# GpSimd's weight sums begin only after the first two token blocks are projected

## The chip, the cores and the metric

The kernel runs on all 8 cores of one Trainium2 chip. The time is device microseconds of the slowest core, the median of the runs shown. Each core has TensorE (PE in the rows; PEld is its weight load), VectorE (DVE), ScalarE (ACT), GpSimd (POOL) and SyncE (SP), which work on their own and wait for one another by semaphores. SP and GpSimd also issue DMAs; SP's go through queue q1 and GpSimd's through queue q0, onto the same 16 DMA engines of the core.

## The reference

One transformer layer in float32 on x of shape (4, 4096, 1024): x plus causal attention of the normalized x (16 heads of 64), then that plus a feed-forward part of its own normalized value, with weights that are -1, 0 or 1.

```python
x = x + attn(layernorm(x), Wqk, bqk, Wv, bv)
h = silu(tlin(n, w1_w, w1_s)) * tlin(n, w2_w, w2_s)    # n = layernorm(x), 4096 hidden
h = gelu(tlin(h, h1_w, h1_s))                          # 4096 x 4096
h = gelu(tlin(h, h2_w, h2_s))                          # 4096 x 4096
x = x + tlin(h, w3_w, w3_s)                            # tlin: x @ w.T * s
```

## The kernel before

Two cores share a batch element; each makes the keys and values of all 4096 tokens and the queries and the feed-forward part of half of them (2048).

**Projection.** The 4096 tokens come in 8 blocks of 512. A block is 24 groups of matmuls: 8 of kind K (128 rows of keys), 8 of kind V (a quarter of the tokens by half of the heads) and 8 of kind Q. Blocks 0 to 6 go K, V, Q and the last one K, Q, V. So the groups are numbered n = 0 to 191, group 47 is the last Q group of block 1, and the semaphore `s_fmm` counts finished groups: it stands at 48 when two blocks are projected. TensorE writes the groups into three PSUM banks in turn (`pf`). ScalarE copies a K or Q group out into one of six buffers `kst` (L1961), VectorE then squares it (`ksq`, L1613), TensorE adds up the squares (`pn`, L1458, from which a bound for the softmax is made), and SP stores `kst` to `k_sp` or `q_sp` in HBM. The next user of a `kst` buffer waits for that store. VectorE copies a V group into `vst` (L1678), and when the eighth one is there SP stores all of `vst`, 1040 KB, to `v_sp` in one DMA (L1253). It stands in SP's queue right ahead of the stores of the block's eight Q groups. Since there are six `kst` buffers, ScalarE's copies of the seventh and eighth Q group wait for the stores of the first and the second.

VectorE also makes the layer norm of the coming blocks: statistics, and per block one small instruction `nb` (L1596, 128x4) with two inputs in SBUF. In block 2 it makes `m` (L1631) and `msx` (L1635), from which TensorE makes a bound (L1462) that it waits for in line. L1739 makes a product of scales once, in block 1.

From group 54 on, the steps of attention are woven in between the groups, and later between those of the feed-forward part, by a table of slots.

**Feed-forward.** Four blocks of 512 tokens follow (the first one's w1/w2 products start with L1519). The two 4096x4096 layers (L1500) are multiplied in seven products of quarter matrices in place of eight, so sums of the weights' quarters are needed. GpSimd makes them.

**GpSimd's program.** It first casts 24 pieces of Wqk and Wv to bf16 (L1331). Then follow 72 jobs of weight sums. A job loads 512 KB of fp8 weights (`qin<-hq`, L1357 for the first job and L1363 for the others, one job ahead), makes four sums (L1368, L1369, L1371, L1373) and stores 512 KB (`hc<-qsum`, L1375). The jobs depend on no result of the projection; what ties them to the rest is that SP's loads of `hc` wait for their stores, and that from the 35th job on (`FIRST_Q = 34`) each job is followed by sums of the operands (`pair_sums`, L1338 to L1343), which wait for VectorE's results in the feed-forward part. TensorE's first 4096x4096 layer waits for those.

Of the kernel before, what the change touches and what calls it, by code (L numbers as in the profile page):

```python
# [845 lines left out]
def _build_ternary():  # L846
# [34 lines left out]
    def sem(name):  # L881
        return es.enter_context(nc.semaphore("s_" + name))
# [125 lines left out]
    s_fmm = sem("fmm")  # L1008
# [69 lines left out]
    def qjob(j):  # L1078

        if j < 64:  # L1080
            layer, o, half = j // 32, j % 32 // 2, j % 2
            return (hq[layer][o, :, :, half * 8:half * 8 + 8, :].rearrange("p a k o -> p a (k o)"),
                    hc[layer][o, :, :, half * 8:half * 8 + 8, :].rearrange("p a k o -> p a (k o)"))
        k = 2 * (j - 64)
        return (yq[:, :, k:k + 2, :].rearrange("p a k o -> p a (k o)"),
                yc[:, :, k:k + 2, :].rearrange("p a k o -> p a (k o)"))

    def slot(m, k):
        return 2 + 16 * m + k
# [231 lines left out]
    def gpsimd_prog(g):  # L1321
        def stage_dst(j):
            if j < 8:
                return wqk_bf[:, :, 1024 + j * 128:1024 + (j + 1) * 128]
            if j < 16:
                return wv_bf[:, :, (j - 8) * 128:(j - 7) * 128]
            return wqk_bf[:, :, (j - 16) * 128:(j - 15) * 128]

        for j in range(24):
            g.wait_ge(s_stg[j % 8], 16 * (j // 8 + 1))  # L1330
            g.tensor_copy(stage_dst(j), stg[j % 8][:]).then_inc(s_cast, 1)  # L1331
        ps = [0]

        def pair_sums(opnd, k):

            x11, x21, x22, t1, t2, t3, t4 = (opnd[:, slot(m, k), :] for m in range(7))
            x12 = opnd[:, 112 + k % 2, :]
            g.tensor_tensor(t1, x12, x11, ALU.subtract).then_inc(s_ps, 1)  # L1338
            g.tensor_tensor(t3, x22, x12, ALU.subtract)
            g.wait_ge(s_ps, ps[0] + 1)  # L1340
            g.tensor_tensor(t2, x22, t1, ALU.subtract).then_inc(s_ps, 1)
            g.wait_ge(s_ps, ps[0] + 2)
            g.tensor_tensor(t4, t2, x21, ALU.subtract).then_inc(s_cmb, 1)  # L1343
            ps[0] += 2

        def after_job(j):

            if FIRST_Q <= j < FIRST_Q + 8:
                for k in (2 * (j - FIRST_Q), 2 * (j - FIRST_Q) + 1):
                    g.wait_ge(s_fd, GA + 4 * k + 4)  # L1350
                    pair_sums(T0, k)
            P = j - FIRST_Q - 8
            if 0 <= P < 32:
                g.wait_ge(s_gel, 2 * P + 2)
                pair_sums(T[1 - P // 16], P % 16)

        g.dma_start(out=qin[0][:], in_=qjob(0)[0]).then_inc(s_qin[0], 16)  # L1357
        for j in range(N_QJOB):
            p = j % 2
            if j + 1 < N_QJOB:  # L1360
                if j >= 1:
                    g.wait_ge(s_qsum, j)
                g.dma_start(out=qin[1 - p][:], in_=qjob(j + 1)[0]).then_inc(s_qin[1 - p], 16)  # L1363
            g.wait_ge(s_qin[p], 16 * (j // 2 + 1))
            if j >= 2:
                g.wait_ge(s_qout[p], 16 * (j // 2))
            q, w = qsum[p], qin[p]
            g.tensor_tensor(q[:, 0, :], w[:, 2, :], w[:, 3, :], ALU.add, saturate=False).then_inc(s_qs, 1)  # L1368
            g.tensor_tensor(q[:, 2, :], w[:, 0, :], w[:, 2, :], ALU.subtract, saturate=False)  # L1369
            g.wait_ge(s_qs, 2 * j + 1)  # L1370
            g.tensor_tensor(q[:, 1, :], q[:, 0, :], w[:, 0, :], ALU.subtract, saturate=False).then_inc(s_qs, 1)  # L1371
            g.wait_ge(s_qs, 2 * j + 2)
            g.tensor_tensor(q[:, 3, :], w[:, 1, :], q[:, 1, :], ALU.subtract, saturate=False).then_inc(s_qsum, 1)  # L1373
            g.wait_ge(s_qsum, j + 1)
            g.dma_start(out=qjob(j)[1], in_=qsum[p][:]).then_inc(s_qout[p], 16)  # L1375
            after_job(j)
        for j in range(N_QJOB, FIRST_Q + 40):
            after_job(j)
        for i in range(2):
            g.wait_ge(s_qout[i], 16 * 36)  # L1380
# [649 lines left out]
    with nc.Block() as blk:  # L2030
        blk.sync(sync_prog)
        blk.gpsimd(gpsimd_prog)
        blk.tensor(tensor_prog)
        blk.vector(vector_prog)
        blk.scalar(scalar_prog)
# [111 lines left out]
```

## Time and profile before

| what | value |
|---|---|
| runs shown, median (lowest to highest) | 3134.06 us (3114.45 to 3134.76), 3 runs |
| profiled execution's own time | 3116.28 us |
| its span on the slowest core, core 0 | 3114.7 us |
| spans of all cores | 3086.3 to 3114.7 us |
| granted TensorE clock, all cores | 0.980 to 0.983 of full |
| busy on core 0 | PE 94%, PEld 67%, ACT 39%, DVE 37%, POOL 27% |
| PE busy from 0 to 600 us, per 100 us | 49, 73, 84, 83, 75, 85 us |

The table says that TensorE is busy nearly all of the span but not in its first 600 us, which is the projection. Rows are cut from one profiled execution; times in them count from the span's start.

### The profile page before, as it was taken

What the parts mean: (1) busy time and instruction counts of PE and PEld (TensorE: products, weight loads), DVE (VectorE), ACT (ScalarE), POOL (GpSimd) and SP (SyncE); (2) the same over time, 40 slices, a digit from 0 to 9 for tenths busy, and PEclk for the clock granted to TensorE, in tenths of its full rate; (3) what the DMA queues carried; (4) which work ended last, traced back from release to release, by engine and by line L of the source; (5) the groups of instructions that cost most, each with busy time, mean ns of one, the idle gap of its engine ahead of it and who ended that gap; (6) DMA issues with size and microseconds to landing.
All of it is one profiled execution on the core that took longest, in us unless ns stands there. A gap on an engine that the chain in (4) does not pass through costs nothing.

```text
span 3114.7 us, 68167 instructions; the slowest of 8 cores (3086.3 to 3114.7 us)
## 1 busy us (share of the span) xinstructions
PE 2927.4 (94%) x25218; PEld 2082.3 (67%) x25218; DVE 1162.7 (37%) x2888; ACT 1219.3 (39%) x1223; POOL 827.6 (27%) x652
## 2 busy tenths in 40 slices
PE   4778878899999999999999999999999999999999
PEld 1434434358878874488888844588878854788885
DVE  3444434332222235433333354333323355433334
ACT  2234432334444423455555515466656612111110
POOL 2789980687878840000000000000000000000000
PEclk8989999999999999999999999999999999999999
DMA  9878764558888984366656663366555563455555
GB/s 250 185 199 216 213 155 92 151 160 230 236 216 233 224 256 137 94 153 157 157 151 160 161 211 107 105 155 154 154 143 157 137 198 105 127 151 151 152 152 178
DMA packets 331776, 523.70 MB, mean 168 GB/s; under 512 B 31552, under 2 KB 142400, under 8 KB 331456
## 3 DMA queue, kind: packets, MB, share of 16 engines
q1 hardware_dynamic: 310720, 443.83, 54.0%
q0 software_dynamic: 20736, 75.51, 7.8%
q8 instruction: 212, 3.47, 0.5%
q14 instruction: 108, 0.88, 0.1%
HBM read 443.59 MB, written 75.63 MB: 167 GB/s over the span
## 4 chain that ended last, share of the span: by engine, by line
PE 87%; DMA 4%; DVE 2%; SPq 2%; issue 2%; ACT 1%; POOL 1%; DVEq 0%; ACTq 0%; POOLq 0%
PE pf L1500 50%; PE pf L1519 14%; PE pf L1556 5%; PE psc L1427 5%; PE pav L1400 4%; PE pf L1481 4%; PE pf L1486 3%; DMA q_sp<-kst 3%; SPq L1176 1%; DMA ring<-yc 1%; PE pt L1448 1%; ACT kst L1961 1%; PE pn L1458 0%; PE psc L1422 0%; DVE xs L1663 0%
## 5 line engine op out<-in xcount | busy, mean ns | idle before, releaser
L1500 PE MATMUL pf<-opnd,ring 128*128 128x256 bf16 x14336 | 1611.4, 273 | 8.2 <-POOL opnd L1343 6.4
L1500 PEld LDWEIGHTS pf<-opnd,ring 128*128 128x128 fp8e4 x14336 | 1386.3, 98 | 252.4 <-issue 92.1
L1912 ACT ACTIVATE ptb<-psc,mb 128x2048 bf16<-128x2048 f32 x192 | 377.6, 1967 | 306.2 <-PE psc L1427 305.2
L1519 PE MATMUL pf<-xn_fm,ring 128*128 128x512 bf16 x2048 | 456.8, 381 | 9.1 <-DMA ring<-w 9.1
L1519 PEld LDWEIGHTS pf<-xn_fm,ring 128*128 128x128 fp8e4 x2048 | 195.4, 98 | 262.1 <-issue 37.9
L1917 ACT ACTIVATE ptb<-psc,mb 128x1024 bf16<-128x1024 f32 (+3 forms) x256 | 192.6, 790 | 243.6 <-PE psc L1427 242.2
L1400 PE MATMUL pav<-vb,ptb 128*128 128x65 bf16 x4352 | 192.1, 194 | 32.0 <-DVE xs L1663 25.9
L1400 PEld LDWEIGHTS pav<-vb,ptb 128*128 128x128 bf16 x4352 | 178.0, 98 | 65.0 <-issue 45.2
L1486 PE MATMUL pf<-xn_fm,wqk_bf 128*128 128x256 bf16 (+1 forms) x1024 | 208.8, 352 | 1.1 <-DVE xn_fm L1602 1.1
L1990 ACT ACTIVATE opnd<-cc,c_sh 128x512 bf16<-128x512 f32 x128 | 92.4, 722 | 294.6 <-DVE cc L1820 293.5
L1556 PE MATMUL pf<-ring,opnd 128*128 128x512 fp8e4 x896 | 198.5, 381 | 7.2 <-DMA ring<-yc 6.0
L2010 ACT ACTIVATE th<-pf,s1h 128x512 f32<-128x512 f32 x128 | 87.9, 687 | 271.1 <-PE pf L1519 271.1
L1427 PE MATMUL psc<-qb,kb 64*128 64x512 bf16 (+3 forms) x1280 | 179.9, 351 | 7.2 <-ACT ptb L1912 7.2
L1556 PEld LDWEIGHTS pf<-ring,opnd 128*128 128x128 bf16 x896 | 87.3, 98 | 111.6 <-issue 11.8
L1961 ACT ACTIVATE kst<-pf,bqk_c 128x256 bf16<-128x256 f32 (+1 forms) x128 | 73.7, 579 | 221.9 <-PE pf L1486 163.4
L1486 PEld LDWEIGHTS pf<-xn_fm,wqk_bf 128*128 128x128 bf16 x1024 | 99.5, 103 | 82.1 <-issue 34.8
L1368 POOL TENSOR_TENSOR qsum<-qin 128x1024 fp8e4<-128x1024 fp8e4 x72 | 145.4, 2020 | 21.8 <-DMA qin<-hq 20.9
L1613 DVE SCALAR_TENSOR_TENSOR ksq<-pf,bqk_c,kst 128x256 bf16<-128x256 f32 (+1 forms) x128 | 78.3, 615 | 192.4 <-ACT kst L1961 189.9
L1373 POOL TENSOR_TENSOR qsum<-qin,qsum 128x1024 fp8e4<-128x1024 fp8e4 x72 | 144.4, 2005 | 10.3
L1776 DVE SCALAR_TENSOR_TENSOR th<-th,pf 128x512 f32<-128x512 f32 x128 | 88.0, 688 | 154.9 <-ACT th L2010 154.0
L1369 POOL TENSOR_TENSOR qsum<-qin 128x1024 fp8e4<-128x1024 fp8e4 x72 | 145.0, 2015 | 0.0
L1371 POOL TENSOR_TENSOR qsum<-qsum,qin 128x1024 fp8e4<-128x1024 fp8e4 x72 | 144.5, 2007 | 0.0
(88 smaller groups left out, 2116.3 us busy)
## 6 DMA issues: line engine op xcount, KB each, us to landing
ring<-hc SPq DMA_DIRECT2D x512, 256.0 KB, 4.0
ring<-hq SPq DMA_DIRECT2D x384, 256.0 KB, 3.9
qin<-hq POOLq DMA_DIRECT2D x64, 512.0 KB, 7.4
hc<-qsum POOLq DMA_DIRECT2D x64, 512.0 KB, 5.9
ring<-w SPq DMA_DIRECT2D x128, 256.0 KB, 2.8
xbuf<-x_kv SPq DMA_DIRECT2D x32, 512.0 KB, 8.5
ring<-yc SPq DMA_DIRECT2D x64, 256.0 KB, 4.2
ring<-yq SPq DMA_DIRECT2D x48, 256.0 KB, 3.8
```

Of the source, the lines that this page charges most:

```text
L1368: g.tensor_tensor(q[:, 0, :], w[:, 2, :], w[:, 3, :], ALU.add, saturate=False).then_inc(s_qs, 1)
L1369: g.tensor_tensor(q[:, 2, :], w[:, 0, :], w[:, 2, :], ALU.subtract, saturate=False)
L1371: g.tensor_tensor(q[:, 1, :], q[:, 0, :], w[:, 0, :], ALU.subtract, saturate=False).then_inc(s_qs, 1)
L1373: g.tensor_tensor(q[:, 3, :], w[:, 1, :], q[:, 1, :], ALU.subtract, saturate=False).then_inc(s_qsum, 1)
L1400: ins = g.matmul(pav[:, t * 65:t * 65 + 65], buf[:, c0:c0 + 128], vb[H % 2][:, 2 * pr + e, :], start=(pr == 0 and e == 0 and t == 0), stop ...
L1427: ins = g.matmul(psc[:, c0 + e * 512 + off:c0 + e * 512 + 512], kb[H % 2][e * 64:e * 64 + 64, pr * 128:(pr + 1) * 128], qb[H % 2][e * 64:e ...
L1486: ins = g.matmul(pf[n % 3][:, 0:w], wqk_bf[:, ic, col0:col0 + 128], xn[:, ic, 0:w], start=(ic == 0), stop=(ic == 7))
L1500: ins = g.matmul(pf[n % 3][:, 0:256], ring[r % NS][:, k * 128:(k + 1) * 128], opnd[:, slot(m, k), :], start=(k == 0), stop=(k == 15))
L1519: ins = g.matmul(pf[n % 3][:], ring[r % NS][:, (j * 8 + ic) * 128:(j * 8 + ic + 1) * 128], xn_fm0[:, ic, :], start=(ic == 0), stop=(ic == 7))
L1556: ins = g.matmul(pf[n % 3][:], T0[:, slot(m, k), tp * 128:tp * 128 + 128], ring[r % NS][:, (k % 4) * 512:(k % 4) * 512 + 512], start=(k == ...
L1912: g.activation(buf[:], psc[:], AF.Exp, scale=0.125, bias=bias).then_inc(s_exp, 1)
L1917: ins = g.activation(buf[:, ui * 1024:ui * 1024 + 1024].rearrange("p (e q) -> p e q", e=2)[:, :, off:512], psc[:, c0:c0 + 1024].rearrange( ...
```

## The change

One wait is put ahead of GpSimd's first job: it waits until `s_fmm` stands at 48, that is until TensorE has finished group 47. What follows in GpSimd's program is the same as before in the same order; the other engines' programs are untouched. (The lines behind it are numbered two higher.)

```diff
@@ gpsimd_prog, behind after_job and ahead of the first job @@
+
+        g.wait_ge(s_fmm, 48)
         g.dma_start(out=qin[0][:], in_=qjob(0)[0]).then_inc(s_qin[0], 16)
         for j in range(N_QJOB):
             p = j % 2
```

On GpSimd, between the last casts and the first job, the built program has this before:

```order
L1331 CAST wqk_bf<-stg 128x8x128 [waits s_stg6]
L1331 CAST wqk_bf<-stg 128x8x128 [waits s_stg7]
L1357 DMA qin<-hq 128x4x1024
L1363 DMA qin<-hq 128x4x1024
L1368 TENSOR_TENSOR qsum<-qin 128x1024 [waits s_qin0]
```

and this now:

```order
L1331 CAST wqk_bf<-stg 128x8x128 [waits s_stg6]
L1331 CAST wqk_bf<-stg 128x8x128 [waits s_stg7]
L1359 DMA qin<-hq 128x4x1024 [waits s_fmm]
L1365 DMA qin<-hq 128x4x1024
L1370 TENSOR_TENSOR qsum<-qin 128x1024 [waits s_qin0]
```

No instruction has moved; the first load, and with it all that GpSimd does later, stands behind a wait that it did not have.

## Rows read from the trace of the kernel before

**Rows 1.** Spans of the cores (the slowest and the fastest)
```profile
core 0: 3114.7 us, clock 0.980
...
core 7: 3086.3 us, clock 0.983
```

**Rows 2.** Chain that ended last, core 0, 0 to 700 us: start, us, what
```profile
143.32 17.48 DMA q_sp<-kst
...
480.39 11.49 DMA q_sp<-kst
```

**Rows 3.** Timeline of TensorE, core 0: start, us, instructions, [idle before <-releaser]
```profile
104.24 0.37 PE L1458 MATMUL pn<-ksq,ohm 128*128 128x256 bf16 x1 [7.87 <-DVE ksq L1613]
...
115.25 0.38 PE L1458 MATMUL pn<-ksq,ohm 128*128 128x512 bf16 x1 [2.28 <-DVE ksq L1613]
...
150.55 1.03 PE L1486 MATMUL pf<-xn_fm,wqk_bf 128*128 128x256 bf16 x8
162.22 0.37 PE L1458 MATMUL pn<-ksq,ohm 128*128 128x256 bf16 x1 [10.63 <-DVE ksq L1613]
...
180.32 0.21 PE L1462 MATMUL pav<-msx,ones 16*128 16x64 bf16 x1 [5.75 <-DVE msx L1635]
...
233.21 0.37 PE L1458 MATMUL pn<-ksq,ohm 128*128 128x256 bf16 x1 [4.47 <-DVE ksq L1613]
...
427.48 0.37 PE L1458 MATMUL pn<-ksq,ohm 128*128 128x256 bf16 x1 [7.45 <-DVE ksq L1613]
...
493.30 0.37 PE L1458 MATMUL pn<-ksq,ohm 128*128 128x256 bf16 x1 [4.11 <-DVE ksq L1613]
...
555.24 9.75 PE L1519 MATMUL pf<-xn_fm,ring 128*128 128x512 bf16 x32 [9.13 <-DMA ring<-w]
```

**Rows 4.** Timeline of GpSimd, core 0
```profile
86.78 0.92 POOL L1357 DMA_DIRECT2D qin<-hq  x1
...
96.21 2.00 POOL L1368 TENSOR_TENSOR qsum<-qin 128x1024 fp8e4<-128x1024 fp8e4 x1 [7.74 <-DMA qin<-hq]
...
463.03 0.75 POOL L1375 DMA_DIRECT2D hc<-qsum  x1 [0.57 <-POOL qsum L1373]
566.09 0.66 POOL L1338 TENSOR_TENSOR opnd<-opnd 128x256 bf16<-128x256 bf16 x1 [102.31 <-DVE opnd L1783]
```

**Rows 5.** DMA in 87:104, core 0: queue: packets, MB, share of 16 engines
```profile
q0 software_dynamic: 288, 1.05, 22.7%
```

**Rows 6.** DMA in 141:162, core 0; the last: issues, KB, us to landing
```profile
q0 software_dynamic: 249, 0.95, 21.5%
...
v_sp<-vst SPq DMA_DIRECT2D x1, 1040.0 KB, 18.2
```

**Rows 7.** DMA in 478:494, core 0
```profile
v_sp<-vst SPq DMA_DIRECT2D x1, 1040.0 KB, 12.6
```

**Rows 8.** Timeline of VectorE, core 0
```profile
110.45 1.82 DVE L1596 SCALAR_TENSOR_TENSOR nb<-mv,rstd 128x4 f32<-128x4 f32 x1
...
112.44 2.00 DVE L1739 TENSOR_TENSOR s<-s1h,c_s 128x32 f32<-128x32 f32 x1
...
168.35 1.65 DVE L1596 SCALAR_TENSOR_TENSOR nb<-mv,rstd 128x4 f32<-128x4 f32 x1
...
173.97 6.21 DVE L1635 TENSOR_TENSOR msx<-msm,eye 16x64 bf16<-16x64 f32 x1
```

**Rows 9.** Line L1596 on core 0, 0 to 560 us: durations, ns min/median/max
```profile
L1596 DVE SCALAR_TENSOR_TENSOR nb<-mv,rstd x9: 161/1497/6133, 16.5 to 529.2; 128x4 f32<-128x4 f32 x9
```

**Rows 10.** Timeline of VectorE, core 1
```profile
169.36 0.38 DVE L1635 TENSOR_TENSOR msx<-msm,eye 16x64 bf16<-16x64 f32 x1
```

**Rows 11.** Timelines of TensorE and of GpSimd, core 7
```profile
522.31 9.61 PE L1519 MATMUL pf<-xn_fm,ring 128*128 128x512 bf16 x32 [9.21 <-DMA ring<-w]
...
533.02 0.66 POOL L1338 TENSOR_TENSOR opnd<-opnd 128x256 bf16<-128x256 bf16 x1 [74.36 <-DVE opnd L1783]
```

## The prediction

> **What bounds the kernel now.** First the spans of the cores: 3114.7 us on core 0, 3086.3 us on core 7 [rows 1]. Then, on both, the first matmul of the feed-forward part: it starts at 555.24 us on core 0 [rows 3] and at 522.31 us on core 7 [rows 11]. From there to the end core 0 takes 3114.7 - 555.24 = 2559.5 us and core 7 takes 3086.3 - 522.31 = 2564.0 us. So the cores differ only in the projection, and a microsecond won or lost there arrives at the end. The change acts in the projection alone.
>
> The chain of waits names the stalls there: at the end of a block it goes through "DMA q_sp<-kst" for 11 to 17 us [rows 2]. The timeline of TensorE shows what that costs: 7.87 us idle behind block 0, 10.63 behind block 1, 4.47 behind block 2, 7.45 behind block 5, 4.11 behind block 6 [rows 3]. The mechanism is in the code: the 1040 KB of `vst` go into SP's queue right ahead of the Q stores, the seventh Q copy waits for the first Q store, and TensorE waits for the square of that copy. So a stall is as long as the store of `vst` takes beyond the time of the Q groups. That store took 18.2 us in block 1 [rows 6] and 12.6 us in block 6 [rows 7].
>
> GpSimd's jobs are the second party. The first load is issued at 86.78 us, the first sum starts at 96.21 us, the store of the 35th job is issued at 463.03 us, and then GpSimd waits 102.31 us for the feed-forward part [rows 4]. So the jobs stand beside the stalls of blocks 0 to 5 and not beside that of block 6. A pace follows: (463.8 - 96.2) / 35 = 10.5 us a job.
>
> The third view is VectorE's timeline. `nb` took 0.161 us at the shortest and 6.133 us at the longest among nine of the same shape [rows 9]; on core 0 it took 1.82 us in block 1 and 1.65 us in block 2, L1739 took 2.00 us and `msx` 6.21 us [rows 8], while `msx` took 0.38 us on core 1 [rows 10]. All are small instructions with their inputs in SBUF; 2.00 us is just what one of GpSimd's sums takes [rows 4], and 6.21 us is three of them and the fraction ahead. These are waits for GpSimd. Cores 0, 3, 4 and 6 have the 6.21 us, and the other four 0.38 us. Behind that `msx` TensorE idles 5.75 us [rows 3].
>
> **What the change moves.** The wait ends with group 47. On core 0 its matmuls start at 150.55 us and take 1.03 us [rows 3], so at 151.6 us; with what is won ahead of it (A and B, 5.8 us), at 145.8 us. GpSimd starts 145.8 - 86.8 = 59 us later than before. No instruction is added or taken out, and only the first load and what follows on GpSimd moves; its queue holds nothing else in this stretch. I work out the terms for core 0.
>
> A. The stall behind block 0, 7.87 us, loses its two loads. They took 22.7% of the 16 DMA engines in the 17 us from 87 to 104 us [rows 5], 3.9 us. Bounds: nothing (the store of `vst` may be limited by itself, and loads of x are in that queue as well) and 7.87. I take 3.5 us, just under the share. Gain 3.5.
>
> B. In block 1, `nb` and L1739 go from 1.82 + 2.00 us to some 0.2 us each, since GpSimd does nothing then. TensorE's idle time behind them is 2.28 us [rows 3]. Bounds 0 and 2.28; I take all of it, as the row's cause is named. Gain 2.3.
>
> C. The stall behind block 1, 10.63 us. GpSimd's queue took 21.5% of 21 us there, 4.5 us [rows 6]. The nearest row without any job is block 6 of the same core, 4.11 us [rows 3], with the store of `vst` at 12.6 us [rows 7]; that would gain 6.5 us. But the new wait ends at the start of this stall, not behind it: TensorE is idle from the end of group 47 on, so 1 MB of first loads still meets the tail of the store. Bounds 2 (as in A, with two loads in it) and 10.6; I take 6.5, as the store should nearly be through by then. Gain 6.5.
>
> D. In block 2 `nb`, `m` and `msx` meet GpSimd's first job in a new phase. Before, `nb` comes 168.35 - 162.22 = 6.1 us after TensorE resumes, and the first sum starts 96.21 - 86.78 = 9.4 us after the first load's issue [rows 3, 4, 8]. With a stall of 4 us, `nb` now comes some 10 us behind group 47, and the first sum 9.4 us behind it: they meet. `msx` comes 5.6 us after `nb`. Either may wait for anything between 0.2 and 6.2 us. The middle of that, 3.1, is 1.5 more than `nb` has here and 3.1 less than `msx`. Bounds: a gain of 5.75 (TensorE's idle time behind `msx`) and a loss of 4.5 (`nb` at 6.1 where it had 1.65, `msx` as now). I take the middle's sum, a gain of 1.5.
>
> E. What comes late. The 35 jobs end near 463 + 59 = 522 us in place of 463, so block 6's store of `vst` gets the company that it did not have. On this core the stalls with jobs beside them in blocks 2 and 5 are 4.47 and 7.45 us [rows 3], 6.0 on the mean, against 4.11: a loss of 1.9, and some more because loads of x follow there. I take a loss of 3; bounds 0.4 and 4. Blocks 3 to 5 keep their jobs; their waits on VectorE are drawn anew, and I count them at nothing.
>
> Sum: -3.5 - 2.3 - 6.5 - 1.5 + 3.0 = -10.8 us. The profiled execution would go from 3116.28 to 3105.5 us. It stands at the lower of the runs shown, where the median, 3134.06 us, stands 18 us above it; nothing in one trace tells what these 18 us are. I take the sum from the median: 3134.06 - 10.8 = 3123.
>
> **A rule beside term D.** `msx` waited 6.21 us, the length of three sums on end [rows 8]. The Trainium skill, "SBUF — State Buffer", section "Who interferes with whom", says that a VectorE instruction with two inputs in SBUF and a GpSimd instruction that reads SBUF exclude each other, and that whoever comes first holds the ports "for the whole instruction". Read so, no wait should be longer than one sum, 2.0 us; `msx` would gain at least 6.2 - 2.0 = 4.2 us and `nb` lose at most 0.35, D would gain 3.8 in place of 1.5, and the sum would be -13 us, 3121 us. The row speaks against it by its 6.21 us: VectorE did not get in between the first and the third sum.
>
> **The rivals.**
>
> R1, larger gain: the slow cores lose all that sets them apart. If A is 7.9, C 10.6 and D 5.75 with B as above and E at its least, the sum is -26 us, 3108 us; the fastest core's span, 28.4 us under the slowest [rows 1], shows that this is within reach. For it: 0.38 us for `msx` is what half of the cores have. Against it: the stall of block 6 is 4.11 us with no job near.
>
> R2, nothing won: what is taken from block 1 comes back. The two first loads sit in block 1's stall as they sat in block 0's, so C is 2 or 3; GpSimd starts at the same place of the program on every core, so all eight may meet `nb` and `msx` at their worst (D +4.5); block 6 costs 4. With A at 2 and B at 2 the sum is -2 - 2 - 2.5 + 4.5 + 4 = +2 us, 3136 us; at A and B nothing, +6. For it: the near coincidence in D. Against it: 18.2 us for the store of `vst` against 12.6.
>
> R3, slower: the jobs come too late. The mechanism is GpSimd's own lead: it waits 102.31 us on core 0 [rows 4] and 74.36 us on core 7 [rows 11], and this lead shrinks by the start's 59 us and by what the projection gains. Some 32 us are left on core 0 and about 10 on core 7, which may itself come 28 us late before it is the slowest. From there on each microsecond is paid in full, as TensorE's first large layer waits for GpSimd's sums. It decides when the 35 jobs take 32 us longer than now, 11.4 us a job in place of 10.5. At 12 us a job they are 52 us late in all, 20 beyond the lead, less the 10.8 won: 3143 us; at 12.5 us a job, 3161 us. Against it: the jobs have their worst company now, in blocks 0 to 5, and keep 10.5 us.
>
> R4, that the wait is passed at once and nothing changes, I rule out: at 86.78 us TensorE has not begun the second block (its stall ends at 104.24 us).
>
> **Chances.** The forecast has 0.56, R1 0.18, R2 0.21, R3 0.05. The bounds of all terms give -28 to about +6 us for the forecast and R1 and R2 together; from the median that is 3106 to 3140. The runs shown spread by 20 us, so the median of the changed kernel may also come from the lower ones (3114.45 - 10.8 = 3104). The range is 3099 to 3141. About 1% of the time, 31 us, is what a measurement of this kernel can tell from no change. Faster by that takes R1's far end or the lower runs with a gain above 12 us: 0.13. Slower takes R3: 0.04. The rest, 0.83, is the same within 1%.
>
> **What would show it.** In the changed kernel's profile GpSimd's first load stands near 146 us, its first sum near 155, and its wait for the feed-forward part has shrunk from 102 to some 30 us on core 0 (A to E as a whole: the first feed-forward matmul near 544 us). The stall behind block 0 is some 4.4 us, that behind block 1 some 4, that behind block 6 some 6 to 7. `nb` and L1739 in block 1 take 0.2 us on every core. `nb` and `msx` in block 2 say which way D went. From the first feed-forward matmul to the end it still takes 2560 to 2564 us. The prediction is wrong if the stalls of blocks 0 and 1 stay at 8 to 10 us without any job beside them (then the store of `vst` limits itself), or if GpSimd no longer waits ahead of its first operand sums.

## The result and the profile after

The changed kernel took 3146.73 us (median of 20 runs, from 3124.17), the kernel before, run beside it on the same chips, 3125.46 us (20 runs, from 3107.85). Both medians hold runs in which a die showed a lower clock; the ratio leaves those out: 1.0061, interval 1.0041 to 1.0082. The change costs 0.6%, some 19 us. The forecast was a gain of 10.8 us, to 3123, and the range ended at 3141. The profiled execution went from 3116.28 to 3132.58 us, and that is the loss to explain.

The spans of the changed kernel, as in [rows 1] (cores 2, 3, 5 and 6 are left out: 3129.8, 3115.9, 3114.4, 3103.9):

```profile
core 0: 3111.4 us, clock 0.980
core 1: 3126.2 us, clock 0.976
...
core 4: 3131.0 us, clock 0.977
...
core 7: 3086.3 us, clock 0.984
```

Core 0, the slowest before, is not slower now. Core 4 is slowest; it had 3106.3 us before. So the rows of after are core 4's. First TensorE's timeline, which answers to [rows 3] (line numbers behind the new wait have moved by 2):

```profile
102.23 0.37 PE L1460 MATMUL pn<-ksq,ohm 128*128 128x256 bf16 x1 [5.68 <-DVE ksq L1615]
...
160.26 0.37 PE L1460 MATMUL pn<-ksq,ohm 128*128 128x256 bf16 x1 [13.00 <-DVE ksq L1615]
...
177.30 0.21 PE L1464 MATMUL pav<-msx,ones 16*128 16x64 bf16 x1 [5.76 <-DVE msx L1637]
...
236.38 0.37 PE L1460 MATMUL pn<-ksq,ohm 128*128 128x256 bf16 x1 [10.60 <-DVE ksq L1615]
...
441.10 0.37 PE L1460 MATMUL pn<-ksq,ohm 128*128 128x256 bf16 x1 [13.07 <-DVE ksq L1615]
...
503.89 0.37 PE L1460 MATMUL pn<-ksq,ohm 128*128 128x256 bf16 x1 [7.57 <-DVE ksq L1615]
...
564.41 8.86 PE L1521 MATMUL pf<-xn_fm,ring 128*128 128x512 bf16 x32 [9.34 <-DMA ring<-w]
```

The stall behind block 0 shrank, to 5.68 us. Those behind blocks 1, 2, 5 and 6 are 13.00, 10.60, 13.07 and 7.57 us. The first feed-forward matmul stands at 564.41 us. Over the eight cores it moved from 537.9 to 552.4 us on the mean, and from 555.2 to 565.4 on the slowest; from there to the end it still takes 2557 to 2568 us. All of the loss lies in the projection.

GpSimd on core 4, which answers to [rows 4], and VectorE, which answers to [rows 8]:

```profile
147.96 0.93 POOL L1359 DMA_DIRECT2D qin<-hq  x1 [61.43 <-PE pf L1488]
...
161.03 2.00 POOL L1370 TENSOR_TENSOR qsum<-qin 128x1024 fp8e4<-128x1024 fp8e4 x1 [11.39 <-DMA qin<-hq]
...
171.15 2.02 POOL L1370 TENSOR_TENSOR qsum<-qin 128x1024 fp8e4<-128x1024 fp8e4 x1
173.11 2.01 POOL L1371 TENSOR_TENSOR qsum<-qin 128x1024 fp8e4<-128x1024 fp8e4 x1
175.07 2.00 POOL L1373 TENSOR_TENSOR qsum<-qsum,qin 128x1024 fp8e4<-128x1024 fp8e4 x1
177.21 2.01 POOL L1375 TENSOR_TENSOR qsum<-qin,qsum 128x1024 fp8e4<-128x1024 fp8e4 x1
...
574.36 0.66 POOL L1338 TENSOR_TENSOR opnd<-opnd 128x256 bf16<-128x256 bf16 x1 [38.22 <-DVE opnd L1785]
```
```profile
108.44 0.16 DVE L1598 SCALAR_TENSOR_TENSOR nb<-mv,rstd 128x4 f32<-128x4 f32 x1
108.77 0.19 DVE L1741 TENSOR_TENSOR s<-s1h,c_s 128x32 f32<-128x32 f32 x1
...
166.39 0.58 DVE L1598 SCALAR_TENSOR_TENSOR nb<-mv,rstd 128x4 f32<-128x4 f32 x1
...
170.94 6.22 DVE L1637 TENSOR_TENSOR msx<-msm,eye 16x64 bf16<-16x64 f32 x1
```

GpSimd starts where the forecast had it, waits 38.22 us for the feed-forward part (23.19 on core 0, 31.29 on core 7), and leaves block 1's `nb` and L1741 at 0.16 and 0.19 us. But `msx` waits through three sums, 171.15 to 177.07 us, and gets its turn in the 0.14 us before the fourth, which needs the third's result. That is so on seven of the eight cores (6.22 us on six, 5.89 on core 6); before it was on four. Only core 7 has 0.39 us.

The stall behind block 1 is the surprise. Here is the DMA view of core 4 from 138 us on; each number of the first line is the rate in one slice of 0.525 us:

```profile
GB/s 0 145 290 90 70 69 66 81 65 77 77 70 72 63 69 61 68 72 75 74 79 38 66 48 47 34 50 49 54 53 54 72 73 94 160 204 191 187 189 290
...
q0 software_dynamic: 120, 0.48, 10.9%
...
v_sp<-vst SPq DMA_DIRECT2D x1, 1040.0 KB, 20.8
```

GpSimd's first load is issued at 147.96 us, and half of the 20.8 us had passed by then, most of it at some 70 GB/s. So no job held the store in this first half. The same view for core 7, the fastest, from 129.5 us on, where the store took 14.4 us:

```profile
GB/s 0 12 286 294 290 157 174 134 117 77 62 75 76 75 72 72 80 85 74 97 96 114 109 97 137 129 141 120 140 70 140 211 267 303 296 209 102 32 16 0
...
v_sp<-vst SPq DMA_DIRECT2D x1, 1040.0 KB, 14.4
```

Here the rate is 290 GB/s for some 1.5 us, falls to 117 to 174, and stands at 62 to 85 from 134 us on. Core 6 had issued its own store of `vst` at 132.31 us. The issue rows in SP's timeline of block 1, first core 4, then core 5, then core 6, then core 7:

```profile
137.80 0.38 SPq L1253 DMA_DIRECT2D v_sp<-vst  x1
...
137.70 0.38 SPq L1253 DMA_DIRECT2D v_sp<-vst  x1
...
132.31 0.38 SPq L1253 DMA_DIRECT2D v_sp<-vst  x1
...
129.57 0.38 SPq L1253 DMA_DIRECT2D v_sp<-vst  x1
```

Cores 4 and 5 issue theirs 0.1 us apart, and both are slow from the start. Each core's times count from its own first instruction; nothing in the trace ties two cores' clocks together, and that they agree is borne out only by how well the falls of the rate fit.

**The theories.** (Their letters are not those of the prediction's terms.)

- P, the partner theory: the store of `vst` slows down while the neighbour core of the pair (2k, 2k+1) stores its own. Before, `msx` took 6.2 us from just one core of each pair, and partners were 13 to 16 us out of step in block 2. Now GpSimd starts at the same place of the program on all cores, `msx` takes 6.2 us from both partners in three of the four pairs, and their stores meet.
- L, the lock theory: the time goes to VectorE's waits for GpSimd alone, `msx` above all.
- S: the store limits itself, whatever runs beside it.
- The crowd theory: all eight cores share one limit.
- The delay theory: the stores only need more time between them.

### The profile page after: what moved, and what is told of

The parts are those of the page before. It is cut to its first block, busy times and chain, and to the rows that moved or that the text cites. A ratio compares the mean times of both kernels' runs of the same rounds, so it can differ in the third digit from the quotient of the medians.

```text
span 3131.0 us, 68168 instructions; the slowest of 8 cores (3086.3 to 3131.0 us)
## 1 busy us (share of the span) xinstructions
PE 2925.8 (93%) x25218; PEld 2081.5 (66%) x25218; DVE 1152.0 (37%) x2888; ACT 1219.4 (39%) x1223; POOL 827.7 (26%) x652
## 4 chain that ended last, share of the span: by engine, by line
PE 85%; DMA 6%; SPq 2%; DVE 2%; issue 2%; ACT 2%; POOL 1%; DVEq 0%; ACTq 0%; POOLq 0%
PE pf L1502 50%; PE pf L1521 13%; PE pf L1558 6%; PE psc L1429 5%; PE pav L1402 4%; DMA q_sp<-kst 3%; PE pf L1483 3%; PE pf L1488 3%; SPq L1176 1%; DMA ring<-yc 1%; DMA qb<-q_sp 1%; PE pt L1450 1%; ACT kst L1963 1%; PE psc L1424 0%; DVE xs L1665 0%
```

## The experiments

**Delay the odd cores.** TensorE of cores 1, 3, 5 and 7 makes 64 matmuls more than the others, some 14 us, ahead of block 1; the product is not used. (Lines behind the new loop are numbered four higher.)

```diff
             if part == "K" and c == 0:
                 g.wait_ge(s_trdv, 4 * (i + 1))
+            if (i, part, c) == (1, "K", 0):
+                with g.Fori(0, 1 + (g.partition_id() & 1) * 16):
+                    for _ in range(4):
+                        g.matmul(pav[:, 0:512], ident[:], xn[:, 0, :], start=True, stop=True)
```

> The changed kernel, and on the odd cores TensorE makes 64 more matmuls of 128x512 (some 14 us) ahead of block 1; the even cores make 4. Theory P (the two cores of a pair, 2k and 2k+1, slow down each other's store of vst when these overlap): with the partner 14 us behind, the even cores' stores no longer overlap from block 1 on; their stalls behind blocks 2, 5 and 6 fall from 8 to 12 us to 4 to 6 us, and their first feed-forward matmul comes 10 to 20 us earlier than in the changed kernel (550, 565, 564, 541 us), at about 530 to 550; the odd cores come only 0 to 8 us later than in the changed kernel although they are delayed by 14. Theory L (the partner does not matter; the loss is the wait of msx and the jobs beside block 6): the even cores stay at 541 to 565 us, the odd cores come 14 us later, at 539 to 572.

Measured: 3108.87 us, slowest span 3107.3; first feed-forward matmul 528.3 us on the mean, 542.9 on the slowest. All cores are earlier than in the changed kernel by 24 us on the mean, those that do nothing but lose their neighbour (555.3 to 524.3) and those that were held back by 14 us too (549.5 to 532.4). Both are more than expected. Core 4's DMA view from 132.7 us on, and GpSimd's first load there:

```profile
GB/s 0 19 296 291 289 187 181 177 137 109 130 159 170 220 197 89 127 0 0 0 125 125 117 273 289 351 336 312 321 190 159 77 111 8 0 31 45 55 66 105
...
v_sp<-vst SPq DMA_DIRECT2D x1, 1040.0 KB, 8.8
```
```profile
142.88 0.93 POOL L1359 DMA_DIRECT2D qin<-hq  x1 [59.11 <-PE pf L1492]
```

The same store of the same core takes 8.8 us in place of 20.8. In neither kernel does a job run beside its first 8.8 us (here the first load comes 1.3 us behind the landing), so S falls. What jobs add while the partner is out of step is read further down, from the kernel before with the same delay.

**msm in PSUM, in the changed kernel.** `msx` then has one input outside SBUF.

```diff
-    msm = [sb(f"msm{i}", [16, 4], F32) for i in range(2)]
+    msm = [pav[0:16, 300 + 4 * i:304 + 4 * i] for i in range(2)]
```

> The changed kernel with the square roots behind msx written to PSUM, so that msx reads one input from SBUF and one from PSUM and no longer waits for GpSimd. Both theories: msx takes 0.2 to 0.4 us on all cores in place of 6.2 on seven. Theory L: the lock was the loss; the first feed-forward matmul comes on the mean at 530 us or earlier (538 before, less A and B), and the kernel is 8 to 15 us faster than the one before. Theory P: all cores lose the wait together, so partners stay in step and their stores of vst go on overlapping; the stalls behind blocks 2, 5 and 6 stay at 8 to 12 us, the mean is 540 to 547 us, and the kernel is within 5 us of the one before or slower.

Measured: 3125.32 us, ratio to the kernel before 1.0002, interval 0.9961 to 1.0043; first feed-forward matmul 545.2 us on the mean, 556.6 on the slowest. On core 4 `msx` is

```profile
163.92 0.20 DVE L1637 TENSOR_TENSOR msx<-pav,eye 16x64 bf16<-16x64 f32 x1
```

and the stores of block 1 still last 13.4 to 18.0 us. So the lock's 6 us are real: without them 7.2 of the 14.5 us come back on the mean. The rest stays, and with it stores that meet; that these are all of the rest is not shown. L alone falls. The Trainium skill, "SBUF — State Buffer", section "Who interferes with whom", says that a VectorE instruction with at most one input in SBUF, outside the two-port modes, does not contend with GpSimd; 6.22 against 0.20 us agrees.

**The same in the kernel before.**

> The kernel before with msx read from PSUM in the same way. Theory P: the wait of msx on one core of each pair was what set the partners 12 us apart; without it more of them stay in step, stores of vst overlap in blocks 2 to 6 with landings of 17 to 22 us and stalls of 8 to 12 us, and the slowest core is no faster than before, 3105 to 3125 us. Theory L: four cores gain 6 to 10 us and nothing is lost, the slowest core ends at 3095 to 3105 us.

Measured: 3116.40 us in the profiled execution, slowest span 3114.8 where before had 3114.7; first feed-forward matmul 537.1 us on the mean, 549.7 on the slowest. Four cores lose a wait of 6.2 us and the mean gains 0.8: partners that stood 13 to 16 us apart in block 2 now stand 1 to 11 us apart, and some meet (stores up to 21.8 us in block 2, 21.2 in block 5). What was a loss for one core was what kept it away from its neighbour.

**The store of vst behind its block's last Q group.** It no longer stands ahead of the Q stores in SP's queue.

```diff
-            elif c == 7:
-                g.wait_ge(s_fd, n + 1)
+            if c == 7 and part == ("Q" if i + 1 < NSEQ else "V"):
+                g.wait_ge(s_fd, PROJ_AT[(i, "V", 7)] + 1)
```

> The changed kernel with the store of vst issued behind the block's eight Q stores in place of ahead of them. If the stalls behind the blocks are the Q stores' wait for that store, as all theories have it, they go, whatever the store takes: the idle time behind blocks 0 to 6 falls from 3 to 13 us each to under 2 us, less what comes back where the next block's V copies wait for vst (0 to 5 us). Gain 30 to 45 us in the slowest core, 3085 to 3100 us. By theory P the stores still overlap and land in 16 to 22 us, which no longer costs. If the stall were due to something else (GpSimd's lock, the squares), it would stay.

Measured: 3119.59 us in the profiled execution, first feed-forward matmul 532.4 us on the mean, 20 less than in the changed kernel, not the gain expected. The stores still last 15 to 19 us in block 1; the queue of Q is free of them, but something else now stands behind them. TensorE on core 2:

```profile
165.03 0.37 PE L1424 MATMUL psc<-mnb,identb 128*128 128x128 bf16 x2 [11.16 <-DMA qb<-q_sp]
```

**Delay by pairs.** The same 64 matmuls, on cores 2, 3, 6 and 7 (`(g.partition_id() >> 1) & 1` in place of `g.partition_id() & 1`).

> The changed kernel, with the same 64 matmuls (some 14 us) ahead of the second block, but on cores 2, 3, 6 and 7: as many cores are out of step as with the odd cores delayed, but the two of each pair stay in step. Partner theory: nothing is won; the stores of vst in block 1 last 14 to 20 us on all cores as in the changed kernel, the first feed-forward matmul comes near 550 us (mean) on cores 0, 1, 4, 5 and 553 to 567 on the delayed four, the slowest near 570 and the span 3130 to 3145. Crowd theory (all eight cores share one limit, so any four out of step are enough): stores of 7 to 11 us in block 1, first feed-forward matmul 528 on the mean and 543 on the slowest, span near 3107, as with the odd cores delayed.

Measured: 3140.30 us, slowest span 3138.8; first feed-forward matmul 550.3 us on the mean, 567.0 on the slowest. Core 0, whose partner is 0.2 us away, from 139 us on:

```profile
GB/s 0 25 298 293 128 86 84 98 75 82 82 91 75 85 88 79 68 81 92 80 82 116 107 52 72 84 106 96 149 82 189 121 129 195 218 265 367 222 217 170
...
v_sp<-vst SPq DMA_DIRECT2D x1, 1040.0 KB, 18.2
```

As many cores are out of step with others as in the first experiment, and next to nothing is won against the changed kernel (550.3 against 552.4 us on the mean, one profile each). That rules out the crowd theory. On the delayed four the expectation was partly missed: their stores took 9.6 to 13.0 us, as these partners happened to stand 5.5 and 4.6 us apart.

**Delay all.** The loop with 17 passes on every core.

> The changed kernel, with the 64 matmuls on all eight cores: everybody is delayed by some 14 us and nobody is out of step. Partner theory: stores of 14 to 20 us in block 1, first feed-forward matmul near 552 + 14 = 566 us on the mean at most, 560 at least (some of the delay lets stores drain), slowest 570 to 580, span 3135 to 3147. Delay theory (the second block only needs more time behind the first one's store): stores under 11 us in block 1, and all cores like the delayed ones of the kernel with odd cores delayed, 532 us on the mean, span near 3107.

Measured: 3139.88 us, slowest span 3138.3; first feed-forward matmul 552.3 us on the mean, 570.7 on the slowest; stores in block 1 of 13.1 to 17.8 us. The delay theory falls. The mean came out 8 us lower than expected: in three of the four pairs partners stood 10 to 13 us apart in block 2 (why was not traced), and only pair 2 and 3, 0.8 us apart, had stores of 20.8 and 19.7 us; it is the slowest pair. The table puts these together: for each pair how far apart the two stores of `vst` are issued, and how long they take to land, both in us.

| kernel, block | cores 0, 1 | 2, 3 | 4, 5 | 6, 7 |
|---|---|---|---|---|
| before, 1 | 2.1: 18.2, 15.3 | 3.2: 14.7, 17.1 | 3.4: 17.2, 13.8 | 9.3: 13.9, 13.4 |
| before, 2 | 13.5: 16.2, 15.5 | 12.9: 14.6, 16.4 | 14.5: 16.1, 15.2 | 16.3: 15.3, 15.4 |
| changed, 1 | 1.2: 19.5, 16.1 | 0.6: 19.9, 18.9 | 0.1: 20.8, 19.1 | 2.7: 18.2, 14.4 |
| changed, 2 | 1.7: 20.5, 19.7 | 1.2: 22.4, 21.4 | 1.1: 22.4, 22.5 | 14.9: 16.5, 15.6 |
| by pairs, 1 | 0.2: 18.2, 17.7 | 5.5: 9.6, 12.9 | 1.2: 17.8, 15.5 | 4.6: 11.0, 13.0 |
| all, 1 | 1.2: 17.7, 14.5 | 0.5: 17.8, 15.9 | 1.6: 17.0, 13.1 | 0.9: 17.7, 14.1 |
| all, 2 | 13.1: 14.6, 13.4 | 0.8: 20.8, 19.7 | 12.0: 15.0, 12.6 | 10.4: 15.3, 11.8 |
| odd cores, again, 1 | 15.1: 8.7, 10.0 | 9.7: 8.5, 11.0 | 13.9: 8.7, 11.0 | 14.7: 9.0, 10.4 |

The partner is not all that counts: in block 2 of the kernel before stores take some 15 us at 13 to 16 us apart. There 1.0 to 1.4 MB of GpSimd's transfers lie within each store; in the last row of the table there is none. What these cost in block 2 was not tested by itself.

**The odd cores' delay, timed.**

> The kernel with odd cores delayed once more, now timed. Partner theory: first feed-forward matmul 528 us on the mean and 543 on the slowest, so 3109 us again, 0.4 to 0.7% under the kernel before. If the single time of 3109 was chance, it comes out within 0.3% of the kernel before.

Measured: 3111.88 us, ratio to the kernel before 0.9995, interval 0.996 to 1.003; first feed-forward matmul 529.6 us on the mean, 550.5 on the slowest. The profile repeats, but the time is that of before, not under it: odd cores carry the delay, and the slowest of eight counts.

**The same delay in the kernel before.**

> The kernel before with the odd cores delayed by the same 64 matmuls. Partner theory: its block 1 alone had partners in step (stores of 13 to 18 us, stalls of 6 to 10.6 us), so only that stall shrinks, to 2 to 5 us: first feed-forward matmul 530 to 538 us on the mean, 540 to 550 on the slowest, span 3100 to 3110. What the change itself is worth once partners are out of step is the distance to the changed kernel with odd cores delayed (528): the predicted gain of A, B and C would be 6 to 12 us, and if the jobs beside the stalls cost nothing, 0 to 3 us.

Measured: first feed-forward matmul 542.7 us on the mean, 558.7 on the slowest, later than expected. Cores 6 and 7 were slowed by something else: from 100 to 200 us their granted clock was 0.75, that of the others 0.86 to 0.96. Without these two it is 539.3 us on the mean and 554.9 on the slowest, still later than expected. The stores in block 1 do shrink, on cores 0 to 5 to 9.9 to 13.1 us. They do so with 0.5 to 0.7 MB of GpSimd's transfers within each; without any, in the two profiles of the changed kernel with odd cores delayed, it is 8.5 to 11.0 us. So jobs beside the store cost some 1.5 us on the mean, where the partner's store costs some 9. But the delayed cores also meet GpSimd's sums. VectorE on core 5, in block 1, and TensorE behind it:

```profile
125.71 6.41 DVE L1600 SCALAR_TENSOR_TENSOR nb<-mv,rstd 128x4 f32<-128x4 f32 x1
...
132.29 2.00 DVE L1743 TENSOR_TENSOR s<-s1h,c_s 128x32 f32<-128x32 f32 x1
```
```profile
135.09 0.58 PE L1458 MATMUL pn<-ksq,ohm 128*128 128x512 bf16 x1 [7.32 <-DVE ksq L1617]
```

The profiled execution took 3138.99 us, but cores 4 and 5 also needed 2585 and 2583 us behind the first feed-forward matmul, where the other six needed 2556 to 2565, so only the stretches of the projection are used here, and of cores 0 to 5 alone. With partners out of step on both sides, this is what the change does to the time from one store of `vst` to the next (mean of these six cores; two profiles of the changed kernel with odd cores delayed):

| from block to block | before, odd cores delayed | changed, odd cores delayed |
|---|---|---|
| 0 to 1 | 63.8 | 55.2 and 58.1 |
| 1 to 2 | 65.1 | 54.4 and 53.9 |
| 2 to 3 | 64.1 | 60.3 and 60.6 |
| 3 to 6, three steps | 191.4 | 192.4 and 192.4 |
| 6 to 7 | 60.8 | 69.0 and 70.4 |
| first feed-forward matmul | 539.3 | 527.3 and 530.8 |

So the change gains 8 to 12 us where partners are out of step; on cores 0, 2 and 4, which carry no delay, it is 526.1 against 519.5 and 519.6 (single profiles, whose cores scatter by 10 us). The sum is near the forecast, and its parts are not. In the step from block 1 to 2, against the second profile: the stall behind block 1 goes from 3.8 to 1.8 us; TensorE's waits for `ksq`, that stall among them, from 7.6 to 4.3; its wait for `msx`, 5.8 us on five of the six cores, to nothing; its busy time from 49.4 to 46.4, for the same matmuls. The windows of that step on core 4, first before, then changed, both with odd cores delayed, show the last of these in the granted clock, 0.87 against 1.00 (us, then busy time of TensorE, weight loads, VectorE, ScalarE and GpSimd, granted clock, DMA share, GB/s):

```profile
136.30:203.30 67.00, 50.56 (x292) 25.39 (x295) 33.67 (x54) 23.93 (x33) 60.39 (x40) 0.87 0.82 195
```
```profile
139.30:190.40 51.10, 44.67 (x294) 23.70 (x298) 25.64 (x54) 24.03 (x33) 35.84 (x23) 1.00 0.81 207
```

That no `msx` meets GpSimd in the delayed changed kernel is a phase that this delay happens to give.

**Towards a faster version.** Odd cores delayed and `msm` in PSUM:

> Two edits of the changed kernel at once: the odd cores delayed by 64 matmuls, and msm kept in PSUM, so that msx no longer waits for GpSimd. Partner theory: the delayed cores gave 528 to 530 us for the first feed-forward matmul on the mean and 543 to 550 on the slowest; msx gives back up to 6 us on the cores where it still waited, so 523 to 527 on the mean, 535 to 545 on the slowest, span 3095 to 3108, 0.2 to 0.8% under the kernel before. If msx in PSUM brings partners back into step (it took the same 6 us from all cores, so the 14 us between partners should stay), stores of vst above 14 us show it and it is no faster than with the delay alone.

Measured: ratio to the kernel before 0.9974, interval 0.9927 to 1.0022; first feed-forward matmul 529.7 us on the mean, later than expected, 543.0 on the slowest. It is no faster on the mean than the delay alone: with that delay `msx` no longer met GpSimd in block 2, and there was little to give back.

The same with the store of `vst` behind the Q groups:

> The same two edits, and the store of vst issued behind its block's last Q group in place of ahead of the Q stores. Partner theory: with partners out of step that store is 6 to 8 us long and its stall 1 to 4 us a block, so moving it can win at most some 12 us more, unless the wait for the loads of q at the start of the first attention step, 11 us where vst was issued late without a delay, takes it back: first feed-forward matmul 515 to 530 us on the mean, span 3090 to 3110.

Measured: 3117.27 us in the fastest run, first feed-forward matmul 530.7 us on the mean, 543.9 on the slowest, over the range given. Stalls behind the stores were 1 to 4 us on the mean already, and moving them gave nothing.

Half the delay, 32 matmuls, some 7 us (`* 8` in place of `* 16`), first without and then with `msm` in PSUM:

> The changed kernel with the odd cores delayed by half as much, 32 matmuls (some 7 us). Partner theory: a store of vst alone lasted 6 to 7 us in block 1, so 7 us between partners are just enough there: stores of 8 to 11 us, first feed-forward matmul near 520 us on even cores and 527 to 535 on odd ones (the delay is 7 us in place of 14), span 3093 to 3103, 0.2 to 0.5% under the kernel before. But msx takes up to 6 us from either partner from block 2 on: where it takes them from the even one, the two fall into step again, stores of 15 us and more come back in blocks 2 to 6, and such a pair is as late as in the changed kernel (540 to 560).

Measured: ratio 0.9977, interval 0.9947 to 1.0006; 532.1 us on the mean, 543.2 on the slowest. The 6 to 7 us that the expectation gives for a store alone is too low: in block 1 it took 8.5 to 9.5 us on the even cores with the longer delay. One pair, 2 and 3, met in block 1 (14.4 and 16.8 us). The 7 us saved on odd cores did not show: by block 2 the partners stood 11 to 24 us apart.

> The same short delay with msm in PSUM, so that msx takes nothing from either partner and the 7 us between them should stay. Partner theory: stores of vst of 8 to 12 us in all blocks, first feed-forward matmul 518 to 525 us on even cores and 525 to 533 on odd ones, span 3090 to 3100, 0.3 to 0.7% under the kernel before, and under the kernel with the delay of 14 us by some 5 us. If the drift of one core's stalls is larger than the 7 us, pairs meet again and it is no better than the changed kernel with msm in PSUM alone (545 on the mean, 3126).

Measured: 3110.80 us, ratio to the kernel before 0.9952, interval 0.9913 to 0.9991; 531.0 us on the mean, 544.0 on the slowest. The ratio lies in the range expected; the first feed-forward matmul (525.8 us on even cores, 536.2 on odd ones) and the stores (up to 20.3 us) do not. Of the five versions timed it is the one whose interval lies wholly under the kernel before, by 0.1%, so that it is faster is weakly shown. Against the changed kernel, at 1.0061, the two ratios make an estimate of 1.1%. The spans of its profile:

```profile
core 0: 3080.8 us, clock 0.984
...
core 4: 3112.0 us, clock 0.979
core 5: 3096.7 us, clock 0.984
core 6: 3080.0 us, clock 0.984
```

Here seven cores end at 3079.6 to 3098.8 us, and core 4 does not: its partner stood only 3.7 us away in block 1, and its stores took 19.0 us in block 2 and 20.3 in block 5. That agrees with P within one run.

## Why the prediction was wrong

**Where it held.** The loss and gain lie in the projection, as the spans less the first feed-forward matmul said. A and B, a gain of 5.8 us: from the store of block 0 to that of block 1 it took 54.9 us before and 48.5 after on the mean, 6.4 less. Of that 5.0 us are TensorE's waits for `ksq`; 1.4 are its busy time at a granted clock of 0.96 in place of 0.92, which no term had. The places of GpSimd's start and first sum were right (144.93 and 156.72 us on core 0 for 146 and 155), and R3 did not come: some 23 to 41 us of GpSimd's lead are left. (The bounds of the terms add up to -26 us at the lower end, not to the -28 it gives.)

**Term C failed.** It took the stall behind block 1 for the work of GpSimd's jobs, and block 6 of core 0, 4.11 us with no job near, for what remains without them. The stall went from 7.8 to 10.8 us on the mean of eight cores. Block 6 was the nearest row without jobs, but it differed in a second thing that the argument did not ask for: partners issued it 11 to 22 us apart there, and 2 to 9 in block 1. The forecast named stalls of 8 to 10 us in blocks 0 and 1 as what would refute it, with the cause "the store of `vst` limits itself". In block 1 that came (block 0 fell to 4.0 us on the mean); the cause is not that: the same store takes 8.8 us once the partner is out of step. Nor was 6.5 us the right size with the neighbour out of the way: the stall is then 3.8 us in the kernel before and 1.8 in the changed one, a gain of 2.0.

**Term D** took the middle of its bounds; `msx` came out at its upper end on seven cores. From block 1 to block 2 the changed kernel takes 5.2 us more (66.2 to 71.4) where C and D said 8.0 less. The reading beside D failed once more: `msx` waited through three sums, not one. The Trainium skill, "SBUF — State Buffer", section "Who interferes with whom", has the quoted words with VectorE's two-port modes; to take them over to `msx` was the prediction's step.

**Blocks 3 to 5 were counted at nothing.** From block 2 to block 3 it is 5.1 us more (63.2 to 68.3), from 4 to 5 3.2 and from 5 to 6 2.4 more, from 3 to 4 1.8 less. The first and the third of these go with partners' stores of blocks 2 and 5 that now meet: 20.1 us where they took 15.6, with the stall at 9.0 for 4.4, and 17.9 where they took 13.9, with the stall at 7.5 for 5.4. The 3.2 us from 4 to 5 hold no such stall (0.7 us on both sides): TensorE waits 1.7 us more for loads of q, and is busy 1.5 us longer at a granted clock of 0.91 in place of 0.93. No term and no rival held this. R2, at 3136 to 3140, came nearest, with "GpSimd starts at the same place of the program on every core", but it drew from it only that all meet `msx`, +2 to +6 us.

**Term E was mis-sized**, 3 us for 7.4. The windows from the store of block 6 to that of block 7 on core 4, before and after (in the same columns as above):

```profile
474.59:535.61 61.02, 51.58 (x305) 27.86 (x306) 28.91 (x59) 19.24 (x30) 0.00 (x0) 0.97 0.46 118
```
```profile
486.17:555.49 69.32, 52.68 (x309) 28.34 (x306) 28.91 (x59) 19.29 (x30) 41.29 (x27) 0.93 0.74 172
```

Over eight cores TensorE's waits for `ksq` grew from 5.4 to 11.4 us, and its busy time from 51.9 to 53.0 at the lower granted clock. E measured the old stall by core 0's 4.11 us; the mean of eight was 2.0, and it became 6.7. With odd cores delayed the stall is 3.5, and still it is 8 to 10 us more in all: VectorE's `nb` of block 7, which no term had, then meets GpSimd, at its worst on core 2 of the second profile:

```profile
488.81 6.71 DVE L1602 SCALAR_TENSOR_TENSOR nb<-mv,rstd 128x4 f32<-128x4 f32 x1
```
```profile
497.10 1.01 PE L1450 MATMUL pt<-identb,xn_tm 128*128 128x128 bf16 x8 [9.62 <-ACT xn_tm L1943]
```

**The sum on the mean of eight cores:** first store 0.8 earlier, then -6.4, +5.2, +5.1, -1.8, +3.2, +2.4, +7.4, together +14.3, and the first feed-forward matmul came 14.5 us later. The forecast summed core 0, and core 0 did gain (555.2 to 549.9 us); the slowest core was then another. A sum for the slowest of eight has to ask of each core what happens to it.

**What stays open.** Why just one partner of each pair met GpSimd in the kernel before was not tried. Nor was it shown what the two cores share, or what slowed cores 6 and 7 in the delayed kernel before. The Trainium skill, "HBM Reference", section "Specifications (TRN2)", says that the two cores of a domain share its bandwidth, some 716 GB/s; that a neighbour matters agrees, but two stores at some 70 GB/s each are far under that figure, so bandwidth alone does not explain the rate.

## What to carry to other kernels

Where several cores run one program, ask what keeps them apart: a change that starts some work at the same place of the program on all cores can bring neighbours into step, and then the same transfer is dear on both. Before a nearby row is taken as the price "without X", list what else differs there, on the neighbour core too. A wait that hits one core of two may be worth keeping, or replacing by a short delay on one of them.

## What the runs showed of the hardware

A store of 1040 KB in 2048 pieces of 520 bytes, with the neighbour of the pair 10 to 17 us out of step and no transfer of GpSimd's beside it, took 8.5 to 9.5 us to landing on even cores and 9.9 to 11.0 on odd ones (block 1). It ran at some 290 GB/s for its first 1.5 us and mostly at 110 to 220 after that (core 4). While the neighbour made the same store it ran mostly at 60 to 90 and took up to 20.8 us. Neighbours in other pairs did not matter: with odd cores delayed, the four even cores issued it within 6 us of one another and it took 8.8 to 9.5 us; with cores delayed by pairs it took up to 18.2. Nearness counts by degrees: 9.6 to 13.0 us at 5 us apart, against 8.5 to 11.0 at 10 to 15.

A VectorE instruction with two inputs in SBUF waited through GpSimd's sums as long as these followed one another without a gap: 6.22 us for three sums of 2.0 us. With one of the inputs in PSUM it took 0.20 us.
